# Issuing the stores of kept attention exponentials from GpSimd's queue

**Profiler page.** How to read it: one execution, slowest core, us unless ns; L and a number is a source line. 1 busy time by engine, 2 the same in 40 slices (tenths; PEclk the granted TensorE clock), 3 DMA queues, 4 the chain that set the end, 5 groups by cost and what they waited for, 6 DMA issues and landing times.

```text
span 873.4 us, 14965 instructions
## 1 busy us (share of the span) xinstructions
PE 845.7 (97%) x5830; PEld 580.4 (66%) x5830; DVE 619.9 (71%) x1685; ACT 346.9 (40%) x427; POOL 30.1 (3%) x44
## 2 busy tenths in 40 slices
PE   6889999999999999999999999999999999999996
PEld 5776566676676777777787877876455555555585
DVE  3789858776697688788798788798455464464465
ACT  4799767566564565455464442122000000000000
POOL 1110000000000000000000000000000000000000
PEclk9899999999999999999999999999999999999999
DMA  8754799966788799899999999990211011011000
GB/s 308 249 194 145 248 331 297 271 190 188 225 227 236 197 238 233 232 244 243 270 249 264 262 263 194 173 159 11 46 44 33 26 34 39 24 33 41 25 26 25
DMA packets 229030, 147.14 MB, mean 168 GB/s; under 512 B 149728, under 2 KB 220768, under 8 KB 220768
## 3 DMA queue, kind: packets, MB, share of 16 engines
q1 hardware_dynamic: 228688, 145.92, 63.8%
q10 hardware_dynamic: 272, 0.26, 0.1%
HBM read 76.94 MB, written 33.55 MB: 127 GB/s over the span
## 4 chain that ended last, share of the span: by engine, by line
issue 89%; DVE 4%; PE 3%; ACT 2%; POOL 1%; DMA 1%; POOLq 0%; DVEq 0%; ACTq 0%
PE ps L476 2%; PE ps L465 1%; DVE values L1004 1%; DVE mask L927 1%; ACT square_junk L729 1%; PE ps L490 1%; ACT similar L738 1%; DVE mask L922 1%; DMA Ph<-in_L_gnn_W_dram 1%; ACT edges L748 0%; DVE exps_split L1033 0%; DVE Ph L1060 0%; POOL rstd L438 0%; DVE Pl L1060 0%; DVE mask L956 0%
## 5 line engine op out<-in xcount | busy, mean ns | idle before, releaser
L589 PE MATMUL ps<-values,Ph 128*128 128x257 f16 x1024 | 279.1, 273 | 3.1 <-DVE Pl L1060 1.7
L591 PE MATMUL ps<-values,Ph 128*128 128x256 f16 x1024 | 280.0, 273 | 0.0
L593 PE MATMUL ps<-values,Pl 128*128 128x257 f16 x1024 | 278.3, 272 | 0.0
L546 PE MATMUL ps<-similar 128*128 128x512 f16 x864 | 199.5, 379 | 2.3 <-DVE exps_split L1033 2.3
L636 PE MATMUL ps<-mask,values 128*128 128x512 f16 x896 | 195.7, 379 | 0.4 <-DVE mask L956 0.4
L956 DVE TENSOR_SCALAR mask<-words 128x512 uint16<-128x512 uint16 (+1 forms) x544 | 128.0, 280 | 46.4 <-PE ps L636 45.8
L636 PEld LDWEIGHTS ps<-mask,values 128*128 128x128 f16 x896 | 87.6, 98 | 103.6 <-DVE mask L956 0.9
L785 ACT ACTIVATE ps<-ps,exp_bias 128x1024 f32<-128x1024 f32 (+1 forms) x80 | 80.0, 1000 | 160.4 <-PE ps L546 160.4
L1033 DVE TENSOR_TENSOR exps_split<-ps,exps_split 128x1024 f16<-128x1024 f32 (+1 forms) x80 | 89.2, 1115 | 76.4 <-ACT exps_split L794 76.2
L546 PEld LDWEIGHTS ps<-similar 128*128 128x128 f16 x864 | 84.1, 98 | 88.5 <-DVE exps_split L1033 3.2
L748 ACT ACTIVATE edges<-adj_in,minus_half 128x2048 uint8<-128x2048 int32 x64 | 128.6, 2009 | 26.7 <-DMA adj_in<-in_adj_dram 26.7
(11 more groups left out here) (111 smaller groups left out, 540.6 us busy)
## 6 DMA issues: line engine op xcount, KB each, us to landing
adj_in<-in_adj_dram SPq DMA_DIRECT2D x64, 1024.0 KB, 6.0
kept_exps<-exps_split SPq DMA_DIRECT2D x112, 256.0 KB, 3.4
X<-in_x_dram SPq DMA_DIRECT2D x4, 1024.0 KB, 8.9
out_dram<-similar SPq DMA_DIRECT2D x7, 512.0 KB, 2.9
exps_split<-in_x_dram SPq DMA_DIRECT2D x4, 512.0 KB, 4.2
mirror_in<-in_x_dram SPq DMA_DIRECT2D x4, 512.0 KB, 4.9
mirror_in<-kept_exps SPq DMA_TRANSPOSE x112, 4.4
similar<-values SPq DMA_TRANSPOSE x64, 2.4
```

The costliest lines, as they stand in the source:

```text
L546: last = nc.tensor.matmul(sim_ps[k % 2][:, kk * SW:(kk + 1) * SW], similar[:, hj, d, ds(jb * P, P)], similar[:, hi, d, s * SW:(s + 1) * SW ...
L589: nc.tensor.matmul(out_ps[:, t, 0:D + 1], hi, row[:, 0:D + 1], start=first and kk == 0, stop=False, skip_group_check=True)
L591: nc.tensor.matmul(out_ps[:, t, 0:D], hi, row[:, LOW:LOW + D], start=False, stop=False, skip_group_check=True)
L593: last = nc.tensor.matmul(out_ps[:, t, 0:D + 1], lo, row[:, 0:D + 1], start=False, stop=end and kk == 1, skip_group_check=True)
```

**Old kernel.**

| | us |
|---|---|
| median of 3 runs | 873.62 |
| lowest, highest | 873.31, 874.48 |
| the profiled execution: its own time | 875.51 |
| the profiled execution: span of the trace | 873.4 |
| PE (TensorE) busy | 845.7 (97%) |
| DVE (VectorE) busy | 619.9 (71%) |
| ACT (ScalarE) busy | 346.9 (40%) |
| POOL (GpSimd) busy | 30.1 (3%) |
| stores of kept exponentials | 112, 3.4 us median from issue to landing |
| mirror transposes | 112, 4.4 us median |

**Computes.**

```python
def _L0_gnn_ref(h, adj, W):
    Wh = h @ W.T
    norms = jnp.linalg.norm(Wh, axis=1, keepdims=True)
    sim = Wh @ Wh.T / (norms * norms.T + EPS)
    mask = (adj > 0) | jnp.eye(N, dtype=bool)
    alpha = jax.nn.softmax(jnp.where(mask, sim, -jnp.inf), axis=1)
    return alpha @ Wh
def _L1_gnn_ref(x, adj, W_self, b_self, W_nb, b_nb, W_comb, b_comb):
    mask = (adj > 0).astype(x.dtype)
    deg = jnp.sum(mask, axis=1, keepdims=True)
    agg = mask @ x / jnp.maximum(deg, 1.0)
    combined = jnp.concatenate([x @ W_self + b_self, agg @ W_nb + b_nb], axis=-1)
    return jax.nn.relu(combined @ W_comb + b_comb)
x = _layernorm(x + _L0_gnn_ref(x, adj, L0_gnn_W), axis=-1)
x = _layernorm(x + _L1_gnn_ref(x, adj, ...), axis=-1)
```

**Modification.** The function `keep_exps` moves from SyncE's program to GpSimd's, with its waits. GpSimd's remaining work is put between the stores: the scaling of the weights (`scale_weights`: a wait, an all-reduce and two powers) after the first round's stores, and the power of the norm of tile `s - 1` after the stores of unit (1, 0) of tile `s`. The loop over the other powers starts at `NS - 1`. SyncE keeps its other DMAs, in the same order.

```diff
--- before.py
+++ after.py
@@ -331,18 +331,6 @@
                         kept[b, ds(c, 1), s, :, :, :, :].rearrange("o r p h n -> (o r p) (h n)")).then_inc(
                             mirror_ready[b], 16)
 
-            def keep_exps(s, c, k):
-
-                for kk in computed(s, k):
-                    b = 2 * pair_of(s, k) + kk
-                    if b > s:
-                        sp.wait_ge(lows, computed_before(s, c, k) + 1)
-                        if s == 1 and c == 0:
-                            sp.wait_ge(kept_done[b], 16 * NC)
-                        sp.dma_start(kept[s, :, b, ds(c, 1), :, :, :].rearrange("t o p h n -> p t (o h n)"),
-                                     exps_split[:, k % 2, kk, :, :, :].rearrange("p t h n -> p t (h n)")).then_inc(
-                                         kept_done[b], 16)
-
             def load_x(part):
 
                 some = NT // NC
@@ -362,7 +350,6 @@
                     if s == 0 and c in (1, 2) and k % 2:
                         load_x(2 * (c - 1) + k // 2)
                     load_ahead(s, c, k)
-                    keep_exps(s, c, k)
                     for tile, r in halves_packed(s, c, k):
                         if tile < NT - 1:
                             next_adj(tile, r)
@@ -425,18 +412,45 @@
             nc.gpsimd.tensor_tensor(out=big[:, 3:4], in0=big[:, 1:2], in1=plus_half[:], op=ALU.pow).then_inc(
                 scale_done, 1)
 
-            pool.wait_ge(msum_done, 1)
-            nc.gpsimd.partition_all_reduce(mscale[:, 1:2], mscale[:, 0:1], P, bass.bass_isa.ReduceOp.max).then_inc(
-                msum_all, 1)
-            pool.wait_ge(msum_all, 1)
-            nc.gpsimd.tensor_tensor(out=mscale[:, 2:3], in0=mscale[:, 1:2], in1=plus_half[:], op=ALU.pow)
-            nc.gpsimd.tensor_tensor(out=mscale[:, 1:2], in0=mscale[:, 1:2], in1=minus_half[:, 0:1],
-                                    op=ALU.pow).then_inc(mpow_done, 1)
-
-            with pool.Fori(0, 2 * NS + 1) as at:
+            def keep_exps(s, c, k):
+
+                for kk in computed(s, k):
+                    b = 2 * pair_of(s, k) + kk
+                    if b > s:
+                        pool.wait_ge(lows, computed_before(s, c, k) + 1)
+                        if s == 1 and c == 0:
+                            pool.wait_ge(kept_done[b], 16 * NC)
+                        pool.dma_start(kept[s, :, b, ds(c, 1), :, :, :].rearrange("t o p h n -> p t (o h n)"),
+                                       exps_split[:, k % 2, kk, :, :, :].rearrange("p t h n -> p t (h n)")).then_inc(
+                                           kept_done[b], 16)
+
+            def scale_weights():
+
+                pool.wait_ge(msum_done, 1)
+                nc.gpsimd.partition_all_reduce(mscale[:, 1:2], mscale[:, 0:1], P, bass.bass_isa.ReduceOp.max).then_inc(
+                    msum_all, 1)
+                pool.wait_ge(msum_all, 1)
+                nc.gpsimd.tensor_tensor(out=mscale[:, 2:3], in0=mscale[:, 1:2], in1=plus_half[:], op=ALU.pow)
+                nc.gpsimd.tensor_tensor(out=mscale[:, 1:2], in0=mscale[:, 1:2], in1=minus_half[:, 0:1],
+                                        op=ALU.pow).then_inc(mpow_done, 1)
+
+            def power(at):
+
                 pool.wait_ge(var_done, at + 1)
                 nc.gpsimd.tensor_tensor(out=rstd[:], in0=rstd[:], in1=minus_half[:], op=ALU.pow).then_inc(
                     rstd_done, 1)
+
+            for s in range(NS):
+                for c in range(NC):
+                    for k in range(UNITS):
+                        keep_exps(s, c, k)
+                        if s > 0 and (c, k) == (1, 0):
+                            power(s - 1)
+                    if s == 0 and c == 0:
+                        scale_weights()
+
+            with pool.Fori(NS - 1, 2 * NS + 1) as at:
+                power(at)
 
 
         @block.tensor
```

**Effect.** The kernel now needs 2.0% more time.

| | before | changed |
|---|---|---|
| median of 4 runs, us | 874.05 | 893.01 |
| lowest, highest | 873.31, 877.24 | 886.76, 895.32 |
| span of the trace | 873.4 | 890.9 |

The changed kernel takes 1.0197 times as long (95% interval 1.0168 to 1.0225). It is 19 us slower, outside the range on record, which ended at 890.

A forecast was written before the change was run, and what follows sets the result against it. TensorE was taken as the bound between 66 and 600 us. 873.6 + 3.6 (its stop) - 1 (SyncE's gain) gives 876.2; about 1 us for slower GpSimd issues makes 877.0 us, range 872.8 to 890.

The forecast's parts named there:

- What bounds the kernel: Between 66 and 600 us TensorE is the bound, busy 528.55 of 534 us; better transfer order returns at most 5.5 us.
- The main cause: Weight scaling between first-tile stores issues the second round's first store about 7 us late; TensorE stands still about 3.6 us.
- the length of that block: GpSimd's scaling in the first tile: all-reduce starts at 92.69 us, last power ends at 101.2.
- The time to landing: The store behind the scaling lands in the median 5.0 us, so the waiting cast starts near 106.2 us.
- The gain of 1 us for SyncE: SyncE's queue loses waits and issue time, so loads and mirror transposes may start earlier: 1 us gained.
- About 1 us more for slower issues on GpSimd: A guess added to the total: store issues are slower on GpSimd, costing about 1 us.
- The rival, VectorE holding up GpSimd's issues: VectorE's work keeps GpSimd from issuing; at 10 us per store the first tile costs 29 us, near 900; chance 0.2.
- The way to "not slower": Stores not queued behind adjacency loads land in about 2.2 us; stall 0.8 us, transposes return 2 us: 872.4 us.

**Why the prediction missed: the main cause was named, its size was wrong.**

**What bounds the kernel: right.** TensorE was to be the bound through the attention, so that what its feeders lose can't be made up. Its busy time is unchanged, 846.7 us against 845.7, and the span grew by 17.5 us. One exception: the last tile of the attention gave 2.7 us back. VectorE seems to set the pace there (before, it was busy 14.79 of the 15 us from 570 to 585, TensorE 13.71); that was not tested.

**The main cause: named, and mis-sized.** The change lets GpSimd issue the stores, with the weight scaling (a wait for norms, an all-reduce and two powers) between those of the first and the second round. The prediction held that the weight scaling between the stores would hold back the next store, whose buffer ScalarE needs, and through it TensorE. That is the largest part of the outcome. With the scaling moved behind the last store, and all stores still on GpSimd, the kernel took 882.2 us instead of 893.0: 10.8 of the 19 us by the medians, 8.8 by the ratios to the kernel before, and in the traces the first tile is 8.7 us shorter. With the scaling in place but a copy in place of its all-reduce it took 881.7. With only the first two rounds' stores on GpSimd and the scaling between them it took 888.4, against 873.8 before.

**The step that failed: the length of that block, and so the stop of TensorE.** The prediction took the block from the trace before (all-reduce at 92.69, last power ended at 101.2) and forecast a stop of 3.6 us. The changed kernel's GpSimd was at it from 88.5 to 107.0 us, and TensorE stopped for 8.54 us. The all-reduce started 1.8 us later (94.50 against 92.69), and the idle time behind it was 4.05 us longer (10.92 against 6.87). In the trace before, the all-reduce starts at once after a wait of 25.33 us, and so idle time of about 6 us, which goes ahead of the instruction when GpSimd has just done something else, didn't show. Part of it, 2.6 us, still fell into the wait for the norms, which VectorE finished at 91.1 us. The larger part of the miss is the idle time behind. The rows of GpSimd, the power behind the all-reduce before, and then both instructions in the changed kernel (idle time in brackets):

```profile
100.06 0.59 POOL L432 TENSOR_TENSOR mscale<-mscale,plus_half 128x1 f32<-128x1 f32 x1 [6.87 <-issue]
```

```profile
94.50 0.47 POOL L430 PARTITION_ALL_REDUCE mscale<-mscale  x1 [5.98 <-issue]
105.89 0.59 POOL L433 TENSOR_TENSOR mscale<-mscale,plus_half 128x1 f32<-128x1 f32 x1 [10.92 <-issue]
```

The idle time in front of it is 0 and 5.98 us, and 5.79 and 5.64 us in two further kernels in which other work of GpSimd comes just ahead of it. The idle time behind it is 6.87 and 10.92 us, 11.91 and 7.70 in those two. "Issue" as the releaser means that no wait of the program explains it. In every trace with the all-reduce a pair of MODIFY_POOL_CONFIG stands ahead of it and another behind it, where each idle stretch begins (88.52 and 94.93 us in the changed kernel; 67.33, at the start of the long wait, and 93.15 before). With a plain copy in its place neither the pairs nor the idle stretches are there. The Trainium skill, page "GPSIMD Engine Reference", section "2.1 Instruction dispatch", gives the first call of newly loaded code about 6 us without an instruction in the profile. The trace agrees: from the pair at 88.52 to the all-reduce it is 5.98 us, and 5.64 where the norms had long been ready. What makes the stretch behind the instruction longer when stores surround it (10.92 and 11.91 us) than when none are left (7.70) was not tested.

**A term that was left out: the clock.** In the stop, and for the first matmuls behind it, TensorE had the lower of its two levels, 1.2 GHz: a granted clock of 0.50 (the first number behind the busy times). It had been idle since 103.6 us when its clock fell, between 108 and 109 us. The twelve similarity matmuls behind the stop took 4.45 us, and 2.75 us in the same group elsewhere:

```profile
113.00:115.00 2.00, 2.00 (x6) 0.73 (x5) 2.00 (x4) 1.86 (x2) 0.87 (x2) 0.50 0.57 223
```

```profile
98.21 2.75 PE L560 MATMUL ps<-similar 128*128 128x512 f16 x12
...
112.15 4.45 PE L560 MATMUL ps<-similar 128*128 128x512 f16 x12 [8.54 <-DVE exps_split L1047]
```

The granted clock is 0.78 as a mean from 112 to 120 us and 1.00 from 120 us on. The stop and the slow matmuls together, 8.5 and 1.7 us, are 10.2 us, close to the 10.4 us by which the first tile grew; with the scaling behind the last store it still grew by 1.7 us, so they needn't be all of it.

**The time to landing: wrong for this store.** The prediction assumed 5.0 us from issue to landing, the median of that stretch before; the store behind the block landed in 2.8 us (106.98 to 109.82). That made the estimate of the stop 2.2 us too long, where the later end of the block made it 5.8 too short (107.0 against 101.2) and TensorE's earlier arrival another 1.2 (103.6 against 104.8): 3.6 - 2.2 + 5.8 + 1.2 is 8.4, against the 8.54 measured.

**The gain of 1 us for SyncE: not resolved.** Loads and transposes that are free to run earlier were to return 1 us. With the scaling last, SyncE free took 882.2 us and SyncE held at its old waits 883.7, ratios to the kernel before of 1.0096 and 1.0098. Each ratio has an interval of nearly 0.4% to either side, about 3 us, so a gain of 1 us is neither shown nor excluded.

**"About 1 us more for slower issues on GpSimd": too small.** With the scaling out of the way the kernel was still 6.8 us above the one before (882.2 against 875.4). The stores in the stretch from 150 to 330 us, before and in the changed kernel: length of an issue in ns (least, median, most), and time to landing.

```profile
L342 SPq DMA_DIRECT2D kept_exps<-exps_split x52: 372/380/1604, 153.4 to 327.8; - x52
...
DMA to landing us min/median/max: 2.2/2.8/5.1
```

```profile
L423 POOL DMA_DIRECT2D kept_exps<-exps_split x52: 750/750/796, 152.4 to 320.3; - x52
...
DMA to landing us min/median/max: 2.5/4.6/8.0
```

The median issue went from 0.38 to 0.75 us and the median landing from 2.8 to 4.6. The loss stands in two places: with the stores of tiles 0 to 3 on GpSimd tile 0 is 3.6 us longer, with those of tiles 4 to 6 on GpSimd tiles 5 and 6 together are 7.7 us longer and the last tile 2.7 us shorter, while the last three pairs of mirror transposes in tile 5 took 6.25 to 8.20 us each in place of 4.90 to 6.22. Whether this is the software queue as such, or that a store now leaves ahead of the transposes where SyncE's order put it behind them, stays open: no kernel with the stores on another hardware queue was run. The two queues also cut a store differently. SyncE's data queue had 228688 packets before and has 169552 in the changed kernel, so each of the 112 stores was 528 packets; on GpSimd's queue (8960 packets) it is 80:

```profile
q1 hardware_dynamic: 228688, 145.92, 63.8%
```

```profile
q1 hardware_dynamic: 169552, 116.56, 52.0%
q0 software_dynamic: 8960, 29.37, 9.4%
```

What the larger packets do to the transposes beside them was not tested either.

**The rival, VectorE holding up GpSimd's issues, with a chance of 0.2 and a time near 900: not seen.** Its sum was wrong as well: it counted 32 units in the first tile, which has 16 (4 rounds of 4), so that its 29 us would have been about 14. An issue took 0.75 us in the median and at most 0.95 over the whole trace; of the 25 issues beside a mask operation of VectorE, 24 took 0.75. The effect ran the other way. The mask unpacking of VectorE, mean of 287 ns before, took 324 in the same stretch with the stores on GpSimd:

```profile
L956 DVE TENSOR_SCALAR mask<-words 128x512 uint16<-128x512 uint16 x76 | 18.6, 287 | 0.0
```

```profile
L970 DVE TENSOR_SCALAR mask<-words 128x512 uint16<-128x512 uint16 x78 | 22.1, 324 | 0.0
```

```profile
155.31 0.49 DVE L970 TENSOR_SCALAR mask<-words 128x512 uint16<-128x512 uint16 x2
...
164.14 0.75 POOL L423 DMA_DIRECT2D kept_exps<-exps_split  x1 [4.21 <-DMA kept_exps<-exps_split]
...
164.39 0.78 DVE L970 TENSOR_SCALAR mask<-words 128x512 uint16<-128x512 uint16 x2
```

Two such operations take 0.49 us alone and 0.78 beside a store's issue. The Trainium skill, page "SBUF — State Buffer", section "SBUF: two separate sides", has VectorE and GpSimd take turns at one pair of ports, where the one that comes second waits. The trace agrees here: the issue had begun at 164.14, and the operations at 164.39 took longer. Over the whole trace, the 27 operations of this form that overlap a store's issue took 520 ns in the mean and 586 at most, the other 453 took 286 ns. In all, the mask operations took 5.9 us more of VectorE's time (133.9 against 128.0); how much of that reached the kernel's time was not measured.

**The way to "not slower", stores that land in 2.2 us on a queue of their own: not seen.** Over the whole trace their median to landing rose from 3.4 to 5.0 us. Only in the first tile's stretch, 66 to 150 us, did it fall, from 5.0 to 4.0 in the changed kernel (with the scaling last it was 5.8), and there the one store that mattered most did land in 2.8 us, but 18.5 us of scaling stood before it.

**What to carry to other kernels.**

Before putting time-critical DMA issues into an engine's program, list what else that program does and how long the engine is taken by it with all idle time around it, not by the busy time of the instruction; a long wait in front of it in the old trace may hide a part. Here a scaling with one all-reduce of 0.47 us took the queue away for 18.5 us, and moving it behind the stores won back 10.8 us of 19. A queue of its own did not make these transfers land sooner (3.4 us became 5.0, with the 16 DMA engines busy for 0.90 of the attention before), and it gives up the order that one queue had kept between stores and the transposes that are needed first. What that order is worth was not measured by itself.

**What the runs showed of the hardware that was not expected.**

- GpSimd's partition all-reduce brings 5.6 to 6.0 us of idle time ahead of it, when other work of GpSimd comes just before, and 6.9 to 11.9 us behind it. Each stretch begins with a pair of MODIFY_POOL_CONFIG. The instruction itself took 0.4 to 0.5 us, and 2.2 us in the two kernels with the stores split over both engines and the scaling last. With a plain copy in its place both idle stretches are gone.
- In a stop of 8.5 us TensorE's granted clock fell to 0.50; it was back at 1.00 within 5 us of work, and twelve matmuls took 4.45 us instead of 2.75.
- A store of 256 KB occupies GpSimd for 0.75 us (at most 0.95 in the changed kernel), also beside VectorE's mask operations, but those 16-bit operations take 0.52 us in the mean and up to 0.59 beside it, where they otherwise take 0.29.
- The same store is 80 packets from GpSimd's queue and 528 from SyncE's.
- Most kernels with stores on GpSimd scatter more: 886.8 to 895.3 us for the changed one, 873.3 to 877.2 for the one before. Not all do: with the copy in place of the all-reduce it was 880.4 to 883.9.
